# The first layer on transposed X: weights first, then the mixing of rows, chunk by chunk

### Which function is being tuned?

```python
# layer 0, per batch item b; x is (64, 1024)
h = gelu(emb @ W0 + b0); h = gelu(h @ W1 + b1)
att = softmax(h @ W2 + b2)                       # 8 modes
agg_w = einsum('bk,koi->boi', att, weight); agg_b = att @ bias_k
y = agg_w[b] @ x[b] + agg_b[b][:, None]          # rows mixed, 64x64
base = y @ W_base.T + b_base                     # 1024 -> 1024
gates = softmax(y @ W_gate.T); thr = sigmoid(y @ W_thr.T + b_thr) / 8
w = relu(gates - thr), normalised over 8 experts
x = x + base + 2 * sum_e w_e * (y @ A_e.T) @ B_e  # 8 experts, rank 16
# layer 1: y = grouped conv (4 groups, 9 taps) + context; the same, with top-2 gates
```

### Which lines change?

The host also hands in X transposed (`xt`). In the first layer X transposed is split and multiplied by the weights directly. Each bank of the product is then copied as a high part (ScalarE) and a low part (VectorE), and `remix` multiplies it by the mixing matrix, itself split in two, in three float32r products into the same bank. The bias of a row is the same over all columns of Y, so its product with the weights is that bias times the column sums of the weights: the sums are added up from the chunks on VectorE and GpSimd, spread over the partitions by `spread` (a matmul by ones), and `rank_one` adds bias times sums to the residual. At the start `high(tile, k)` makes two of the three products of a chunk, `low(tile, k)` the third, each over three banks. The three banks of a tile are multiplied one after the other rather than together, in tiles 2 to 6. The diff, cut to constants, functions and orders:

```diff
+CHUNK_ORDER = {n: (0, 1, 2) if n == 2 else (2, 0, 1) for n in range(8)}
+TURNED_ON_PE = (0, 1, 2, 6, 7, 14, 15)
+LOW_W = ((0, 1, 3, 4, 6, 7), (0, 2, 4, 6))
+LOW_W_POOL = ((2, 5), (1, 3, 5, 7))
...
+        def bank(n, b):
+            return psT[:, b, :] if n == 2 and b < 2 else psB[:, 3 * (n % 2) + b, :]
...
+            sp.dma_start(conds[:, 0:ends[3]], condw[:, 0:ends[3]]).then_inc(cond_in, 16)
+            sp.dma_start(xt_tile(0)[:, 0:HB], xt[0:P, 0:HB]).then_inc(first_half_in, 16)
+            load_w(range(0, 2))
+            sp.dma_start(xt_tile(0)[:, HB:H], xt[0:P, HB:H]).then_inc(x_loaded[0], 16)
+            load_xt(1)
+            load_w(range(2, 4))
+            sp.dma_start(mixT, mixw).then_inc(mix_in, 16)
             load_w(range(4, KT))
...
+                if n == STEPS - 2:
+                    sp.wait_ge(sums_spread, 3)
+                    sp.wait_ge(cond_out, 16)
+                elif n == STEPS - 1:
+                    sp.wait_ge(ranked, STEPS)
+                else:
+                    sp.wait_ge(y_chunk, NC * (n - STEPS) + NC)
+                sp.wait_ge(stored[par], 16 * (j - STEPS // 2 + 2))
+                load_conv(n + 2)
...
+            def high_part(n, b):
...
+                if q >= 2:
+                    act.wait_ge(remixed, q - 1)
+                nc.scalar.copy(part_hi[:, q % 2, 0:chunk_cols(b)], bank(n, b)[:, 0:chunk_cols(b)]).then_inc(part_hi_ready, 1)
+            def split_x(n, h):
...
+            def low_part(n, b):
+                q = place(n, b)
+                cols = slice(0, chunk_cols(b))
+                dve.wait_ge(part_hi_ready, q + 1)
+                nc.vector.tensor_tensor(part_lo[:, q % 2, cols], bank(n, b)[:, cols], as_f32(part_hi[:, q % 2, cols]),
+                                        ALU.subtract).then_inc(part_lo_ready, 1)
...
+            def rank_one(n):
+                dve.wait_ge(res_ready, n + 1)
...
+                b = row_bias[:, n:n + 1]
+                tile = res[:, n % 2, :].rearrange("p (h r q) -> p h (r q)", h=2, q=Q)
+                w = BANKN[0]
+                nc.vector.scalar_tensor_tensor(tile[:, :, 0:w], col_sums[:, 0:2 * w].rearrange("p (h c) -> p h c", h=2), b,
+                                               tile[:, :, 0:w], ALU.mult, ALU.add)
+                nc.vector.scalar_tensor_tensor(tile[:, :, w:HB], col_sums[:, 2 * w:H].rearrange("p (h c) -> p h c", h=2), b,
+                                               tile[:, :, w:HB], ALU.mult, ALU.add).then_inc(ranked, 1)
...
+                if layer == 0:
+                    dve.wait_ge(remixed, place(n, 2) + 1)
...
+                    nc.vector.scalar_tensor_tensor(low_gates[:, :], gate_sums[:, :], row_bias[:, n:n + 1], product,
+                                                   ALU.mult, ALU.add).then_inc(ag_copied, 1)
+                    dve.wait_ge(ag_copied, n + 1)
+                    gates0(n, low_gates[:, ER:ER + EXPERTS]).then_inc(wts_ready, 1)
```

VectorE's order in the first layer and where the second begins:

```diff
+                elif n == 2:
                     low_ht(0, 0)
+                    place_m(1)
+                    low_part(1, 2)
+                    low_part(1, 0)
+                    rank_one(0)
+                    weigh(1, 0)
+                    low_part(1, 1)
                     add_rest(0)
...
                     emit(0, 0)
...
+                    low_part(2, 0)
+                    place_m(2)
+                    low_ht(1, 0)
+                    rank_one(1)
+                    low_part(2, 1)
+                    add_rest(1)
+                    emit(1, 0)
+                elif n == 3:
+                    low_part(2, 2)
+                    weigh(2, 0)
+                    place_m(3)
+                    low_part(3, 2)
+                    low_ht(2, 0)
+                    rank_one(2)
+                    add_rest(2)
+                    weigh(3, 0)
+                    low_part(3, 0)
+                    emit(2, 0)
+                    turn_squares(3)
...
+                    low_part(n - 1, 1)
+                    low_ht(n - 1, 0)
+                    rank_one(n - 1)
+                    place_m(n)
                     add_rest(n - 1)
...
+                    emit(n - 1, 0)
+                    low_part(n, 2)
+                    weigh(n, 0)
+                    low_part(n, 0)
+                    if pe_turns(n, 0) is None:
+                        turn_squares(n)
...
+                elif n == STEPS - 1:
+                    low_part(n - 1, 1)
+                    low_ht(n - 1, 0)
+                    rank_one(n - 1)
+                    place_m(n)
...
+                    add_rest(n - 1)
...
+                    emit(n - 1, 0)
+                    rank_one(n)
```

TensorE:

```diff
+            def remix(n, b):
+                q, cols = place(n, b), chunk_cols(b)
+                if q == 3 * n:
                     pe.wait_ge(m_ready, n + 1)
...
+                pe.wait_ge(part_hi_ready, q + 1)
+                pe.wait_ge(part_lo_ready, q + 1)
+                high, low = part_hi[:, q % 2, 0:cols], part_lo[:, q % 2, 0:cols]
+                for matrix, part in ((Mhi, high), (Mhi, low), (Mlo, high)):
+                    last = mm(bank(n, b)[:, 0:cols], matrix[:, :], part, start=(matrix is Mhi and part is high),
+                              stop=(matrix is Mlo))
+                last.then_inc(remixed, 1)
...
+            def spread(out, part):
+                mm(out, nc.const_aps.tensor(1.0, (P, P), F32), part, start=True, stop=True).then_inc(sums_spread, 1)
...
+                    high(0, 4)
+                    low(0, 2)
+                    high(1, 2)
+                    low(1, 1)
+                    high(0, 5)
+                    low(0, 4)
+                    high(0, 6)
+                    high(1, 3)
+                    low(1, 2)
+                    low(0, 5)
+                    high(0, 7)
+                    low(0, 6)
+                    low(0, 7)
...
+                    low(1, 3)
+                    high(1, 4)
+                    pe.wait_ge(w_summed, KT - 1)
+                    spread(psT[:, 1, 0:NAG[0]], gate_sums[:, :])
+                    low(1, 4)
+                    high(1, 5)
+                    remix(0, 2)
+                    low(1, 5)
+                    high(1, 6)
+                    remix(0, 0)
+                    low(1, 6)
+                    pe.wait_ge(w_summed_pool, KT - 1)
+                    spread(psT[:, 0, :], sums[:, 0:HB])
+                    pe.wait_ge(gate_sums_copied, 1)
+                    spread(psT[:, 1, :], sums[:, HB:H])
+                    high(1, 7)
+                    turn(0)
+                    low(1, 7)
+                    return
...
+                    for k in range(KT):
+                        if k == 0:
+                            pe.wait_ge(col_sums_copied, 1)
+                        base(n, lay, k, (0,))
+                        if k == 1:
+                            remix(0, 1)
+                        if k == 4:
                             up(0, 0)
-                    for c in range(NC):
-                        mix(3, c)
+                        if k == 6:
+                            remix(1, 2)
+                    for k in range(KT):
+                        base(n, lay, k, (1,))
+                        if k == 1:
+                            remix(1, 0)
+                        if k == 3:
+                            remix(1, 1)
+                        if k == 6:
+                            turn(1)
+                    for k in range(KT):
+                        base(n, lay, k, (2,))
+                        if k == 2:
+                            up(1, 0)
+                        if k == 4:
+                            remix(2, 0)
+                        if k == 6:
+                            remix(2, 1)
+                    return
...
+                if lay1 == 0:
+                    for k in range(KT):
+                        base(n, lay, k, (2,))
+                        if k == 2:
+                            remix(n - 1, 1)
+                        if k == 5:
+                            up(n - 1, 0)
+                    for k in range(KT):
+                        base(n, lay, k, (0,))
+                        if k == 4:
+                            remix(n, 2)
+                    for k in range(KT):
+                        base(n, lay, k, (1,))
+                        if k == 5:
+                            remix(n, 0)
+                        if k == 6 and pe_turns(n, 0) is not None:
+                            turn(n)
                     return
                 if lay1 is None:
...
-                    if k == TURN_AFTER[lay] and pe_turns(n - 1, lay0) is not None:
+                    base(n, lay, k, (2, 0, 1) if n == STEPS - 1 else range(3))
+                    if n == STEPS - 1 and k == 1:
+                        remix(n - 1, 1)
+                    if n == STEPS - 1 and k == 2:
+                        up(n - 1, 0)
+                    if n > STEPS and k == TURN_AFTER and pe_turns(n - 1, lay0) is not None:
```

(184 more changed lines are left out.)

581 lines of the change are left out of this document (235 added, 346 removed).

### What does the profiler show before the change?

One profiled execution on the slowest core, in us unless ns is written; L12 is line 12 of the kernel. 1 busy time (PEld: TensorE's weight loads), 2 busy tenths in 40 slices (PEclk: granted clock), 3 DMA queues, 4 the chain that ended last, 5 costly groups with the idle time before them and its releaser, 6 DMA issues.

```text
span 290.4 us, 5341 instructions; the slowest of 8 cores (287.8 to 290.4 us)
## 1 busy us (share of the span) xinstructions
PE 285.1 (98%) x1715; PEld 277.1 (95%) x1715; DVE 166.3 (57%) x526; ACT 60.8 (21%) x140; POOL 101.2 (35%) x144
## 2 busy tenths in 40 slices
PE   8989999999999999999999999999999999999995
PEld 8879998999999999999999999999999999999994
DVE  0599537757656583724576473654727538285461
ACT  2477621111311020205531001010100101001000
POOL 3089940564343473343529430210303003030300
PEclk9999999999999999999999999999999999999999
DMA  6999291634072304748660591927829085400412
GB/s 175 297 326 354 77 340 48 193 112 104 0 152 87 129 26 120 216 148 140 167 201 0 140 161 73 190 37 166 135 82 203 17 208 90 137 10 1 146 71 75
DMA packets 30187, 38.85 MB, mean 134 GB/s; under 512 B 10496, under 2 KB 21328, under 8 KB 30160
## 3 DMA queue, kind: packets, MB, share of 16 engines
q1 hardware_dynamic: 29840, 38.03, 49.9%
q10 hardware_dynamic: 320, 0.48, 0.8%
HBM read 30.11 MB, written 8.40 MB: 133 GB/s over the span
## 4 chain that ended last, share of the span: by engine, by line
PE 97%; DVE 1%; issue 1%; DVEq 0%
PE psB L1024 62%; PE psT L1003 10%; PE psB L1050 8%; PE psB L1127 8%; PE psT L987 4%; PE psT L1057 4%; PE psB L987 1%; DVE Wlo L745 1%; PE psB L1037 0%; DVE Y L708 0%; PE psT L1066 0%; DVE outb L769 0%; PE psB L1101 0%; DVEq L96 0%; PE psB L1098 0%
## 5 line engine op out<-in xcount | busy, mean ns | idle before, releaser
L1024 PE MATMUL psB<-Whi,Yhi 128*128 128x384 f32 (+1 forms) x336 | 82.4, 345 | 0.0
L1024 PE MATMUL psB<-Wlo,Yhi 128*128 128x384 f32 (+1 forms) x336 | 80.4, 339 | 0.0
L1024 PE MATMUL psB<-Whi,Ylo 128*128 128x384 f32 (+1 forms) x336 | 80.2, 339 | 0.0
L1024 PEld LDWEIGHTS psB<-Whi,Yhi 128*128 128x128 f32 x336 | 59.9, 189 | 1.6 <-issue 0.2
L1024 PEld LDWEIGHTS psB<-Whi,Ylo 128*128 128x128 f32 x336 | 61.2, 188 | 0.0
L1024 PEld LDWEIGHTS psB<-Wlo,Yhi 128*128 128x128 f32 x336 | 61.1, 189 | 0.1
L442 POOL TENSOR_TENSOR res<-res,bias 128x256 f32<-128x256 f32 x32 | 23.0, 749 | 93.0 <-DMA res<-x_scratch 93.0
L897 DVE STREAM_TRANSPOSE HT<-weighted_low 32x32 f32<-32x32 f32 x176 | 35.6, 202 | 2.2
L769 DVE TENSOR_TENSOR outb<-psB,res 128x512 f32<-128x512 f32 (+1 forms) x33 | 20.8, 669 | 27.9 <-PE psB L1050 27.6
L420 POOL TENSOR_TENSOR Wlo<-stage,Whi 128x290 fp32r<-128x290 f32 (+1 forms) x28 | 30.6, 1125 | 15.3 <-DVE weighted_low L886 9.1
L1003 PE MATMUL psT<-taps,conv_x 128*128 128x128 f32 x256 | 31.1, 275 | 0.0
(11 more groups left out here) (128 smaller groups left out, 271.4 us busy)
## 6 DMA issues: line engine op xcount, KB each, us to landing
stage<-in_l0w SPq DMA_DIRECT2D x8, 580.5 KB, 14.7
stage<-in_l1w SPq DMA_DIRECT2D x8, 580.0 KB, 7.5
x_scratch<-outb SPq DMA_DIRECT2D x8, 512.0 KB, 3.4
conv_x<-x_scratch SPq DMA_DIRECT2D x16, 256.0 KB, 7.2
res<-x_scratch SPq DMA_DIRECT2D x8, 512.0 KB, 6.8
conv_x<-x_scratch SPq DMA_DIRECT2D x16, 254.0 KB, 8.4
out<-outb SPq DMA_DIRECT2D x7, 512.0 KB, 2.9
Xraw<-in_x SPq DMA_DIRECT2D x6, 512.0 KB, 5.6
```

The costliest lines, as they stand in the source:

```text
L1024: last = mm(psB[:, 3 * par + b, 0:cols], y, w[:, k, BANK0[b]:BANK0[b] + cols], start=(k == 0 and y is yh and w is Whi), stop=(k == KT - 1 ...
```

### How long did it take before?

| | |
|---|---|
| time, median of 3 | 291.43 us (291.12 to 292.46) |
| the profiled execution: its time, its span on the slowest core | 291.92 us, 290.4 us |
| busy TensorE / VectorE / ScalarE / GpSimd | 98% / 57% / 21% / 35% |
| TensorE in the chain of waits | 97% of the span |
| granted TensorE clock, the eight cores | 0.993 to 1.000 |
| loads of the convolution's input, from issue to landing (medians) | 7.2 and 8.4 us |

### Did it help?

New time over old: 1.146, so slower.

The changed kernel took 335.37 us (median of 4, 332.01 to 344.99) against 291.43 us. The ratio is 1.146, 95% interval 1.137 to 1.156; times the 291.4 us of before that is 334.0 us, slower by 42.6 us. The changed kernel and its variants spread more than the kernel before; executions with a die at a lower clock, or more than 1.5% above the fastest, are left out of the ratios, which leaves none of the second experiment and two of the fourth (321.7 and 322.6 us). The profiled execution has a span of 330.5 us on its slowest core, 40.1 us more than before.

The account below looks back on a forecast made before the run. TensorE was taken to bound the kernel where the change acts. The terms, 291.4 - 0.9 + 1.4 + 2 + 1, were summed to about 294.5 us; 294.0 us was predicted, 8 times in 10 between 289.0 and 297.5.

Parts of the forecast that it names:

- small waits in the middle of the kernel: Products passing through ScalarE and VectorE: 1.4 us lost in tile 2, about 2 us in tiles 3 to 5.
- the start: Up to tile 1's end at about 42.8 us: weights' arrival and TensorE's work set the pace, gaining some 0.9 us.
- The terms of the sum: Whole kernel: 291.4 - 0.9 + 1.4 + 2 + 1, given as about 294.5 us.
- `remix` against mixing: First layer's tiles on TensorE: nine products take 1.60 us against 1.78 for mixing, only 0.18 us less per tile.
- Tile 2's wait for a low part: Between `remix(1, 2)` and `remix(1, 1)`: VectorE needs about 4.6 us against 3.2 of TensorE work, 1.4 us lost.
- Tiles 3 to 5: Gates, two low parts and squares, some 8.7 us, stand against 8.0 us: about 2 us lost in all.
- Tile 9's convolution: Its loads wait for `rank_one(7)` and come about 1 us late.

Follow-up runs that it names:

- the second experiment: Changed kernel with GpSimd adding the bias to the residual of tile n one step later, behind the low part of X of tile n+1: 344.44 us, inconclusive.
- the fourth: Changed kernel with mixing weights' load first, residual behind the low part of X, and column sums in the eighth weight chunk's place: 321.7 and 322.6 us.

### Why was the prediction wrong?

The direction was right (slower), the size was not: 294.0 us and at most 297.5 were forecast, 335.4 were measured. The direction came from small waits in the middle of the kernel; the start, where most was lost, had been forecast as a gain. The terms of the sum also add up to 294.9 us, not to the 294.5 written there, which matters little beside a miss of 41. Gains below are counted from 334.0 us (331.3 to 336.8), the measured ratio times the time of before, that is from a loss of 42.6 us.

- **Main cause.** TensorE stopped for late work of VectorE, GpSimd and ScalarE and for late loads. With the mixing weights loaded first, six of seven column-sum additions left out, the residual behind the low part of X, the sums' last use earlier and all turns of the first layer on TensorE, the kernel took 303.4 us: 30.6 of the 42.6 us were gone. (Without these additions the bias term of the output is incomplete: the run prices them and is no kernel to use.) The largest part measured by itself is the start. The mixing weights' load put first gave 7.3 us; leaving out six of seven additions as well gave 6.9 more, 14.2 us together.
- **The start: the step that failed.** The prediction said that the fifth weight chunk's arrival and TensorE's own work set the end of tile 1 at 42.8 us, a gain of 0.9 us. The changed kernel began tile 2 at 56.31 us, 13.5 us later. The sum held TensorE's work against the weights' arrival and put the new work of VectorE and GpSimd at nothing. In the chain of waits GpSimd alone leads from the load of the mixing weights to tile 2:

```profile
7.36 12.79 DMA mixbuf<-in_mixw
20.29 1.86 POOL mixbuf L469
...
54.80 1.37 POOL Ylo L510 x2
56.31 1.61 PE psT L1114 x6
```

  That load landed at 20.2 us, and 36 us of GpSimd's queue followed, 12.8 us of them additions for the column sums. VectorE's fourteen additions took 12.3 us, 8.2 us of them ahead of its last low part of the weights. With the load first tile 2 began at 51.71 us, with the additions out as well at 45.17, with all edits named above at 43.70, near the 42.8 of the sum. Adding up each engine's queue to tile 2's start would have shown it.
- **An unequal price.** VectorE's addition of 512 columns was 0.69 us with GpSimd idle and 1.23 us beside GpSimd's work. The Trainium skill, SBUF — State Buffer, section "SBUF: two separate sides", says that VectorE and GpSimd share a pair of ports that one instruction holds exclusively, VectorE's two-input operations against GpSimd's reads among them. The rows agree as far as they go: both engines read two operands there, and VectorE's operation grew by 0.54 us.
- **`remix` against mixing: held.** Nine products were put at 1.6 us by the pace of before, against 1.78 us for the mixing that they replace; a chunk's three took 0.53 to 0.55 us in the chain wherever the clock was full. TensorE's work was not the loss.
- **Tile 2's wait for a low part: held.** VectorE's gates and one low part were to take 1.4 us longer than the TensorE work beside them; TensorE waited 1.62 us for that low part.
- **Tiles 3 to 5: right mechanism, wrong size.** Gates, two low parts and the turned squares on VectorE were to cost 2 us in all; TensorE's waits for these low parts were 4.7 us, and tile 6, which has no squares, added 1.3. Turning the tiles on TensorE was only tried together with other edits.
- **Tile 9's convolution: right mechanism, wrong size.** The load of its input was forecast 1 us late; TensorE waited 5.7 us for it (3.7 to 7.2 on the eight cores). The load was to be issued after the last use of the column sums, `rank_one(7)`, and that ended late, as the chain of waits of the changed kernel shows:

```profile
171.10 0.97 DVE res L766
172.07 0.97 DVE res L768
...
175.11 7.38 DMA conv_x<-x_scratch
182.50 0.25 issue
182.74 3.75 PE psT L1092 x16
```

  Putting the sums elsewhere removed that wait, and the kernel took 326.5 us, 7.5 less, although the move brought a wait of its own (5.9 us).
- **Left out altogether: GpSimd's order.** The low part of X for tile 3 stood behind the residual of tile 2, whose buffer is freed only when VectorE emits tile 0; TensorE waited 4.35 us on the slowest core and 1.0 to 2.0 us on six others. With the residual behind it that wait vanished from the trace. No time of that kernel can be compared as a whole; on the dies whose cores were all granted 0.94 or more of the clock, the slowest core was some 3 us faster by the medians.
- **The clock: a price on some waits only.** After the 3.02 us of waiting before tile 2 products soon came every 0.32 us, and from 60.5 us on every 0.18 us again; from 12.2 to 53.3 us the granted clock was 0.83 on average. The Trainium skill, TensorE: Matmul & The Clock Gate, Part 1, says that the clock falls to 1.2 GHz when TensorE has been idle and returns when it is busy; the rows agree. Up to tile 2 the chain is GpSimd's, so the low clock added nothing there. Behind the three later stops, before tiles 2 and 3 and before tile 9's convolution, TensorE itself is in the chain; at tile 3 it shows (first two rows behind the stop, last two at full clock):

```profile
83.14 3.29 PE psB L1114 x9
86.44 1.00 PE psB L1073 x3
...
106.78 1.62 PE psB L1114 x9
...
113.52 0.55 PE psB L1073 x3
```

  Behind the stop before tile 2 the same comes to 1.7 us more (1.61, 0.96 and 2.38 us against 1.06, 0.55 and 1.62), and the first half of tile 9's convolution took 3.75 us instead of 1.78: an estimated 5.8 us in all. With idle stretches filled by matmuls that nobody reads the clock rose to 0.979 to 0.995 and the kernel took 330.8 us, only 3.2 less: at the start TensorE then waited longer for the same late work, and before tile 2 the fillers lasted longer than the wait that they filled, by an estimated 2.0 us on the slowest core. Either way the clock is the smaller part of 42.6 us.

What stays open: the 12.0 us that were left over the kernel before (a tile in the middle of the first layer still took 17.3 us against 16.0, so part of them is the products' way through ScalarE and VectorE), how the last 16.4 us divide between order, turns and the convolution's load, and what the clock costs by itself.

### What carries over to other kernels?

Where TensorE is 97% of the chain, a change that swaps its work for equal work is not neutral if it gives VectorE and GpSimd more: sum every engine's in-order queue up to the next point where TensorE needs it, and begin each queue with the landing time of its first load. Work that is needed late (here the column sums, the residual) goes behind work that is needed soon, and a buffer shared for its space can hold up a load two tiles on. Low clock after a stop is added to the wait only where TensorE is in the chain of waits behind it, and fillers that are to show its price must end before the work that TensorE waits for.

### What was not expected of the hardware?

The mean granted clock over the eight cores rose from 0.971 to 0.990 with fillers; by the two means that is an estimated 6 us of 330, and the time fell by 3.2, in part because the fillers themselves held TensorE. And VectorE's operations grew beside GpSimd by amounts that did not follow their size: up to 0.61 us on 0.69 us (1.30), and up to 0.61 us on 0.30 us (0.91). While GpSimd stood between two instructions (32.70 to 34.21 us in the chain), VectorE's low part of a weight chunk took 1.36 us, as with GpSimd idle (1.37); beside GpSimd's work it took 1.81 and 1.84.
